# 75 columns of absent nodes left out of the counting and dense sums, and a weighted sum written out without loops

**Profile.** The page is one execution under the profiler, slowest core; times in us unless marked ns, Lnnn a source line. Parts: engine busy times, 40 slices in busy tenths (PEclk is TensorE's granted clock), DMA queues, the critical chain, the costliest instruction groups (busy, mean ns, idle before and its releaser), DMA issues. The chain is left out here.

```text
span 6657.1 us, 91573 instructions
## 1 busy us (share of the span) xinstructions
PE 5195.0 (78%) x22747; PEld 3550.6 (53%) x22748; DVE 3514.9 (53%) x7704; ACT 2499.8 (38%) x5918; POOL 1679.7 (25%) x1614
## 2 busy tenths in 40 slices
PE   6939998999796999998999497674756666326886
PEld 3516664444584777766788375463334444213476
DVE  9837777778553444443000334324489999664111
ACT  7947774666230000002223000232456565311343
POOL 5877770000011000001111300144334444010012
PEclk9979998999798999998999799786767777668888
DMA  1113333333363222220356421365234444310055
GB/s 30 23 20 99 102 101 111 151 150 152 114 198 90 70 71 70 73 63 30 112 188 197 131 71 38 102 198 164 68 95 134 135 134 135 84 47 2 26 153 170
DMA packets 407368, 682.81 MB, mean 103 GB/s; under 512 B 72610, under 2 KB 304813, under 8 KB 406573
## 3 DMA queue, kind: packets, MB, share of 16 engines
q1 hardware_dynamic: 328684, 490.20, 22.9%
q0 software_dynamic: 74016, 186.25, 10.3%
q10 hardware_dynamic: 4512, 4.46, 0.2%
HBM read 511.42 MB, written 169.02 MB: 102 GB/s over the span
## 5 line engine op out<-in xcount | busy, mean ns | idle before, releaser
L1784 POOL DMA_INDIRECT e_xb<-table,source x188 | 180.7, 961 | 2383.7 <-issue 1925.1
L1099 DVE TENSOR_TENSOR a_diff<-a_cu 128x640 f32<-128x640 uint16 x480 | 396.2, 825 | 628.0 <-PE a_pa L1137 628.0
L995 PE MATMUL ty_pc<-ty_ohr,ty_ohl 128*128 128x512 bf16 (+1 forms) x3416 | 661.2, 357 | 2.5 <-DVE ty_ohl L934 2.5
L2629 POOL DMA_INDIRECT mx_at_rows<-heads,mx_at_ix x416 | 483.6, 1162 | 617.4 <-PE mx_at_pa L2675 514.6
L1137 PE MATMUL a_pa<-a_diff,y_sb 128*128 128x320 f32 (+1 forms) x2000 | 549.0, 435 | 63.4 <-DVE a_diff L1106 63.4
L1762 DVE TENSOR_TENSOR e_ys<-e_py,e_bl 128x256 f32<-128x256 f32 x188 | 79.9, 425 | 970.4 <-PE e_py L1711 970.4
L1741 ACT ACTIVATE e_h<-e_phid,e_b 128x256 f32<-128x256 f32 (+1 forms) x760 | 333.1, 438 | 689.0 <-PE e_phid L1699 671.6
L969 ACT CAST ty_new<-ty_pc 128x512 uint16<-128x512 f32 x854 | 449.8, 542 | 265.2 <-PE ty_pc L995 265.2
L1699 PE MATMUL e_phid<-e_xt,e_w 128*128 128x256 f32 (+1 forms) x2800 | 526.2, 346 | 2.9 <-ACT e_xt L1729 2.9
L1711 PE MATMUL e_py<-e_wl,e_h 128*128 128x256 f32 x2288 | 512.4, 379 | 0.0
L995 PEld LDWEIGHTS ty_pc<-ty_ohr,ty_ohl 128*128 128x128 bf16 x3416 | 314.0, 98 | 349.8 <-DVE ty_ohl L934 4.2
(11 more groups left out here) (611 smaller groups left out, 8992.4 us busy)
## 6 DMA issues: line engine op xcount, KB each, us to landing
counts<-ty_snap SPq DMA_DIRECT2D x122, 800.0 KB, 3.3
a_cu<-counts SPq DMA_DIRECT2D x500, 160.0 KB, 2.2
mx_work<-bc SPq DMA_DIRECT2D x160, 320.0 KB, 3.6
e_w<-in_L_ffn_W SPq DMA_DIRECT2D x33, 1024.0 KB
e_wl<-in_L_ffn_W SPq DMA_DIRECT2D x32, 1024.0 KB, 7.9
e_wl<-in_L_ffn_Wd SPq DMA_DIRECT2D x32, 1024.0 KB, 5.7
ybuf<-e_ys POOLq DMA_DIRECT2D x78, 256.0 KB
e_w<-in_L_ffn_w SPq DMA_DIRECT2D x16, 1024.0 KB
```

The source lines that it names most:

```text
L995: mm = pe.matmul(pc[:, q, 0:w], ohl[:, h, j, ts(q, P)], ohr[:, h, j, 0:w], start=j == 0, stop=j == ROWS - 1)
L1099: v.tensor_tensor(diff[:, m % DIFFS, :], cu[:, s % R, :], cu[:, (s - 1) % R, :], ALU.subtract).then_inc(done, 1)
L2629: g.indirect_dma_start(self.rows[:, h * STEP + j, :], None, self.table, bass.IndirectOffsetOnAxis(ap=self.ix[:, h, j:j + 1], axis=0)).then ...
```

**Old kernel.**

- median of 3 runs: 6660.32 us (6659.06 to 6661.24)
- the profiled execution: 6658.88 us, span 6657.1 us
- PE, PEld busy: 5195.0 us (78%), 3550.6 us (53%)
- DVE, ACT, POOL busy: 3514.9 us (53%), 2499.8 us (38%), 1679.7 us (25%)

**Reference program.**

```
h = x @ W.T                                          # layer 0
out = segment_sum(edge_weight[:, None] * h[dst], src) # by source row
# layer 1, three times; layer 2 has the same sum once
norm = dinv[src] * dinv[dst]                          # with a loop at every node
h = relu(segment_sum((h @ W[l])[src] * norm, dst) + b[l])
```

**Patch.**

`Tally.width` and a new `width(p, q)` in `dense_layers` stop at node 3125, so the last counting bank is 53 wide instead of 128 and two of the four matmuls in the last pass of each dense layer are 245 wide instead of 320. A memset clears the columns no longer written, once in each phase. `aggregate` has no loops any more, on any engine; `a_ix`, its copies and the semaphore `staged` are gone. POOL reads the list itself and waits, once in four columns, for PE's sums.

```diff
@@ aggregate
-    iters = ST // RING
+    QUARTER, NB, split = RING // 4, 4, SecondSort.HALVES * HALF
-        ix = ph.sb("ix", [P, RING], U32)
...
-                with g.Fori(0, iters) as i:
-                    for j in range(RING):
-                        if j % HALF == 0:
-                            g.wait_ge(staged, 2 * i + j // HALF + 1)
-                            g.sem_inc(passed, 1)
-                        g.indirect_dma_start(rows[:, j, :], None, table,
-                                             bass.IndirectOffsetOnAxis(ap=ix[:, j:j + 1], axis=0)).then_inc(landed[j].sem, 16)
+                for col in range(ST):
+                    if col >= RING and col % QUARTER == 0:
+                        g.wait_ge(summed, col - RING + QUARTER)
+                    g.indirect_dma_start(rows[:, col % RING, :], None, table,
+                                         bass.IndirectOffsetOnAxis(ap=gi[:, col:col + 1], axis=0)).then_inc(landed[col % RING].sem, 16)
...
-                v.tensor_copy(ix[:, 0:HALF], gi[:, 0:HALF]).then_inc(staged, 1)
-                v.tensor_copy(ix[:, HALF:RING], gi[:, HALF:RING]).then_inc(staged, 1)
+                v.memset(acc[:, :, :].rearrange("p k n -> p (k n)"), 0.0).then_inc(added, NB)
+                one_hots(0)
+                sort.clear(v)
+                sort.lane_hots(v, 0, 0)
+                for half in range(ST // HALF):
+                    tiles = load_tiles(v, number, own, half * HALF)
+                    if half + 1 < ST // HALF:
+                        one_hots(half + 1)
+                    if half < SecondSort.HALVES:
+                        sort.lane_hots(v, half + 1, (half + 1) % 2)
+                    for col in range(half * HALF, half * HALF + HALF):
+                        sums = acc[:, :, ts(tiles[col % HALF], P)]
+                        v.wait_ge(summed, col + 1)
+                        v.wait_ge(added, col + NB)
+                        v.tensor_tensor(sums, sums, pa[:, col % NB, 0:D].rearrange("p (k n) -> p k n", k=KD), ALU.add).then_inc(added, 1)
+                sort.write(v)
...
@@ Tally.width
-        return min(cls.WIDE, NP - a * cls.WIDE)
+        return min(cls.WIDE, N_NODES - a * cls.WIDE)
@@ tally_edges
+                c(v.memset(new[:, :, N_NODES:NP], 0))
@@ dense_layers
+        def width(p, q):
+            return min(H, N_NODES - p * W - q % 2 * H)
...
-                        a.copy(k.t[:, q // 2, p * W + q % 2 * H:p * W + (q % 2 + 1) * H], pa[:, q, 0:H]).then_inc(taken, 1)
+                        a.copy(k.t[:, q // 2, ds(p * W + q % 2 * H, width(p, q))], pa[:, q, 0:width(p, q)]).then_inc(taken, 1)
...
                 v.sem_inc(diffed, R)
+                v.memset(k.t[:, :, N_NODES:NP], 0.0).then_inc(emptied, 1)
...
                             pe.wait_ge(wld, 32 * len(turned))
+                            pe.wait_ge(emptied, 1)
...
-                        mm = pe.matmul(pa[:, q, 0:H], xs[l % 2][0:rows, s, ts(q // 2, P)], diff[0:rows, m % DIFFS, ts(q % 2, H)], start=s == 0, stop=s == NT - 1)
+                        mm = pe.matmul(pa[:, q, 0:width(p, q)], xs[l % 2][0:rows, s, ts(q // 2, P)], diff[0:rows, m % DIFFS, ds(q % 2 * H, width(p, q))], start=s == 0, stop=s == NT - 1)
```

More of the change, by code:

```diff
@@ L723, in load_tiles, with aggregate @@
     return [eng.snap(r, min_val=0, max_val=NT - 1) for r in registers]
-def aggregate(nc, name, k, lists, table, acc, clear, second=None):
+def aggregate(nc, name, k, lists, table, acc, second):
     gi, kl, wl, own = lists
-    iters = ST // RING
+    QUARTER, NB, split = RING // 4, 4, SecondSort.HALVES * HALF
     with Phase(nc, name) as ph:
-        staged, landed, passed = ph.sem("staged"), ph.row_dmas(RING, 16 * iters), ph.sem("passed")
+        landed = ph.row_dmas(RING, 16 * (ST // RING))
         oh_ready, summed, added = ph.sem("oh"), ph.sem("summed"), ph.sem("added")
-        ix = ph.sb("ix", [P, RING], U32)
         rows, oh = ph.sb("rows", [P, RING, D]), ph.sb("oh", [P, RING, P])
-        NB = 4
         pa = ph.ps("pa", [P, NB, 512])
-        sort = SecondSort(ph, k, second) if second is not None else None
-        split = SecondSort.HALVES // 2 if sort else 0
+        sort = SecondSort(ph, k, second)
         with nc.Block() as b:
@@ L776, in sweep @@
[L776 to L804, removed]
+                def one_hots(half):
+                    for col in range(half * HALF, half * HALF + HALF):
+                        v.tensor_scalar(oh[:, col % RING, :], k.iota[:, 0:P], kl[:, col:col + 1], wl[:, col:col + 1], ALU.is_equal, ALU.mult).then_inc(oh_ready, 1)
@@ L806, in _ @@
+                sort.write(v)
+            @b.scalar
+            def _(a):
+                sort.tile_hots(a)
             @b.tensor
             def _(pe):
[L808 to L816, removed]
-                        mm.then_inc(summed, 1)
-                        if sorting:
-                            sort.column(pe, 2 * i + j // HALF, j // HALF, j % HALF)
@@ L821, in _ @@
[L821 to L824, removed]
-                    sort.end(pe)
-                    for i in range(split, iters):
-                        sweep(i, False)
-                else:
-                    with pe.Fori(0, iters) as i:
-                        sweep(i, False)
+                sort.begin(pe)
+                for col in range(ST):
+                    landed[col % RING].wait(pe, 16 * (col // RING) + 16)
+                    pe.wait_ge(oh_ready, col + 1)
+                    pe.wait_ge(added, col + 1)
+                    for q in range(KD):
+                        mm = pe.matmul(pa[:, col % NB, ts(q, P)], rows[:, col % RING, ts(q, P)], oh[:, col % RING, :], start=True, stop=True)
+                    mm.then_inc(summed, 1)
+                    if col < split:
+                        sort.column(pe, col // HALF, col // HALF % 2, col % HALF)
+                    if col == split - 1:
+                        sort.end(pe)
```

21 lines of the change are left out of this document (3 added, 18 removed).

**Estimate beforehand.** PE streaming bounds counting and dense sums; in the weighted sum POOL's gathers decide, the DVE and PE chain close. 25.0 + 15.4 + 19 = 59.4 us less gives 6601 us for the median, range 6592 to 6617.

**Outcome.** The edit saved 0.78% of the run time.

| | before | after |
|---|---|---|
| median | 6660.78 us (6659.06 to 6665.13, 4 runs) | 6609.38 us (6607.11 to 6610.79, 4 runs) |
| profiled execution, span | 6658.88, 6657.1 us | 6608.81, 6607.0 us |
| ratio after to before | | 0.9922, interval 0.9904 to 0.9939 |

The change gains 51.4 us between the medians, 50.1 between the two profiled executions. The forecast was 59.4 us less, 6601 us, with a range of 6592 to 6617. All three parts gained, two a little less than forecast, and some microseconds came back in phases that nobody edited.

What follows compares the result with a forecast made beforehand.

Steps and rivals of the forecast that it cites:

- Dense sums: Last pass of each dense layer: narrower matmuls save 25.0 us over 100 steps, range 21 to 25.
- The step of 1.90 us: Dense last pass: DVE's differences come 1.90 us apart, 2.15 elsewhere.
- the near miss of the weight loads: Dense sums: loads of 0.190 us stay just under narrowed instructions of 0.206; 10 ns longer each would lose 4 us.
- Counting: Last counting bank at 53 columns saves 0.13 us in each of 122 groups, 15.6 us; net 15.4 after a memset.
- Rival 1: Counting: narrow matmuls gain nothing because loading 128 columns of weights spaces them; 6617 us, chance 0.11.
- Weighted sum: Weighted sum: POOL's gathers, 1.25 us apart without a stop, decide; 19 us saved, from 12 to 23.
- both begin 1.4 us earlier: Start of the weighted sum: without the copies, DVE's memset and POOL's first gather start 1.4 us earlier.
- The forecast for DVE and PE: Weighted sum: without copy and loop turn, a half of 8 columns takes 9.8 us, at worst 10.0.
- the waits' price of nothing: Weighted sum: POOL's new wait for PE's sum of the column 12 before, once in four columns, rarely holds.
- Rival 2: Weighted sum finds another wait, tile-number loads stay at 0.64 us; 6611 us at half the gain, 6620 at none; chance 0.13.
- Rival 3: Weighted sum gains the DVE chain's 28 us, needing gathers under 1.25 us apart; 6592 us, chance 0.06.
- Rival 4: Weighted sum: freed gathers collide with DVE and come every 1.60 us; slower, 6747 us, chance 0.03.

Runs made afterwards that it cites:

- p_dense2: Kernel before with only the whole dense-sums change, matmul line included: median 6642.87 us, ratio to before 0.9968.
- p_dense: Kernel before with only the dense change's narrower copies and memset, its matmuls left wide: median 6662.56 us, ratio to before 0.9997.
- nb7: Changed kernel with 7 PSUM banks instead of 4 between PE and the adds: median 6609.19 us, ratio to before 0.9918.
- best: Changed kernel with unused list slots pointing to different rows and ACT, its loop written out, clearing the adds' target instead of DVE: median 6600.83 us, ratio 0.9907.
- spread: Changed kernel with unused list slots pointing to a different row per partition, two more DVE operations: median 6608.40 us, ratio to before 0.9919.
- wide3: Changed kernel with the third dense layer's last-pass matmuls 320 columns wide again: median 6616.17 us, ratio to before 0.9930.
- p_sum: Kernel before with only the weighted-sum change: median 6646.71 us, ratio to before 0.9972.

**Why the prediction was right, and where it was off.**

The three mechanisms were right, each shown by a run of its own part. The sum of 59.4 us was 8.0 too high between the medians and 9.3 between the profiled executions: 1.2 came on top in the dense sums, 1.6 were missing in counting, 2.4 in the weighted sum, and 6.5 came back in phases that the prediction did not look at. 6609.38 us lies just above the 6595 to 6608 that it gave for all three gains, and within the range only because the range left room for rivals that did not come true.

**Dense sums, right.** 25.0 us forecast; 26.2 in the changed kernel (858.8 + 297.1 to 839.3 + 290.4), 25.6 in *p_dense2*. The step of 1.90 us is exact, the near miss of the weight loads didn't happen, and copies and memset were worth nothing.

**Counting, right in mechanism and nearly in size.** 15.4 us forecast, 13.8 by the phase in the two profiles. The group period forecast for the changed kernel, 5.28 us, is exact, and so is the narrow matmul: 0.026 us, four to a bank. Slightly off is what it was compared with. The 128-wide matmul was put at 0.059 us, as the remainder of 5.41 less six rounded banks; its starts are 0.056 us apart. (0.13 us in 122 groups are also 15.9 us, and not 15.6.) The median group fell by 0.125 us, and from the first to the last add of a snapshot (L941, then L899) the time fell from 651.8 to 636.9 us, by 14.9. So some half a microsecond was mis-sized. The other microsecond lies at the start: the granted clock rose to 2.4 GHz 3.3 us after the first matmul of the groups before, 5.6 us after it in the changed kernel, and the first snapshot was added 10.1 and 11.2 us after it. That is chance: with the counting of before, *p_dense* has 5.8 and 11.1. The added memset (0.18 us and 0.47 idle behind it) stands ahead of counting in the table's columns, in the hand-over: from the last add of the weighted sum to counting's first matmul it takes 8.0 us before and 8.3 after, so 0.2 was about right. Rival 1 is out: the starts are 25 to 28 ns apart, and no floor at 62 ns shows. The Trainium skill, "TensorE: Matmul & The Clock Gate", section "Wait — 56ns, not 53.3ns?", has a floor of about 25 ns between starts; these traces agree, with 25 ns at 53 and at 25 columns. Its rule of 62 ns is for hardware decode off; no run here tells whether that held.

**Weighted sum, right in mechanism, the size off by 2.4 us.** 19 forecast; by the last add, 1026.40 to 1008.28, less the 1.5 us by which the first sort was early, 16.6 came. That POOL decides was right: *nb7* changes nothing, and *best* and *spread* gain by moving POOL's start and its transfers. Two terms were off. The step "both begin 1.4 us earlier" gave 0.3: the idle time before the memset isn't the copies' but stays when they go. And from the second gather (476.71) to the last (998.47) it took 521.8 us for 414 gathers, 1.260 each; the forecast had 1.252 and 2 us on top, 520.3. The forecast for DVE and PE (9.8 us a half) and the waits' price of nothing held, and the stretch from the last gather to the last add stayed (10.1 before, 9.8 after). Rival 2 is out: DVE idles 0.47 to 0.48 us between halves and not 0.64, and POOL's new wait costs nothing. Rival 3 is out: no gathers come closer than 1.25 us. Rival 4 (gathers stretched by DVE) is out too: they average 970 ns as in the earlier trace rows. One argument against it was weaker than it looked. It said that past the loops the gathers keep 1.25 us, but those gathers were still in a loop: before the change POOL's loop runs all 26 turns, and only DVE and PE have the last one written out.

**What no step had: time given back elsewhere.** The three parts come to 56.6 us, the profiled execution gained 50.1. Of the 6.5 missing, 3.0 are in the phase after L3, 50.3 us where it took 47.3. There the clock spent 6.8 us more at 1.2 GHz, and the table in the experiments ties that to the moment at which it fell. The other 3.5 us lie scattered over the rest of the unedited phases. Their sum is 4205.1 to 4207.9 us in the four profiles with wide counting and 4206.8 to 4213.4 in the ten with narrow counting, 3.4 us more on the mean. In one of them, right behind counting, the clock is seen again: it takes 61.5 to 61.6 us in *p_dense* and *wide3* with 27 us at 1.2 GHz, 63.1 to 63.2 in *before*, *p_sum* and *p_dense2* with 32, and 64.3 to 64.6 in the nine others with 34. One kernel with wide and one with narrow counting share the shortest time, so the width alone doesn't decide here either. For the other phases no run here tells how.

**What to carry to other kernels.**

Where an engine is full at full clock, columns that nobody needs are worth their streaming time, down to a floor per instruction (here 25 ns between starts); take the cost of a narrow instruction from its starts and not from what rounded rows leave over. Where no engine is full, list the periods of all chains for the same piece of work: the longest (in the changed kernel the issue of gathers, 10.0 us for eight) says what an edit can win; four banks or seven made no difference to it. A phase behind a full one can give or take a few microseconds through the moment at which the clock falls, when the full phase changes its length, and judge edits of under 0.2% by phase, not by total.

**What the runs showed that I had not expected.**

- 128 reads of one DRAM row keep the DMA engines busy 0.84 of the time at 79 GB/s, where 128 different rows take 0.34 at 105 GB/s; adds then come about 1.6 us apart instead of 1.4. Padding that points to one row isn't free, and the cure costs two vector operations.
- One gather that starts beside a DVE memset of 5.39 us takes 6.98 us instead of 1.00 and ends 0.94 us after the memset, and everything queued behind it on POOL is late by as much: *best* won 5.3 us by moving that memset to ACT.
- The time of an unedited 47-us phase moved by -1.3 to +3.4 us with the width of the matmuls ahead of it, at a mean granted clock of 0.85 and 0.80, and by 1.2 us with the same matmuls ahead of it, at 0.86 and 0.82. It goes with the moment at which the clock falls behind the full phase.
- What rounded rows leave over misleads: the narrow matmul seemed to cost 30 ns after subtraction, where its starts are 25 to 28 ns apart.
